# Own-block masks of a graph attention kernel made by one instruction a tile, and handed to TensorE in halves of a chunk

### What does this kernel compute?

```python
def _L0_gnn_ref(x, h0, a, temp, adj, l):
    feat_1 = x @ a[:Fdim]
    feat_2 = x @ a[Fdim:]
    e = jax.nn.leaky_relu(feat_1 + feat_2.T, ALPHA)
    att = jnp.where(adj > 0, e, NEG_INF)
    U = jax.nn.softmax(att, axis=1)
    P = 0.5 * U
    prop_u = U @ x
    rowsum = jnp.sum(U * P, axis=1)
    coe = jax.nn.sigmoid(temp)
    xi = x * rowsum[:, None]
    feat_odd = prop_u - xi
    feat_even = x + prop_u - xi
    feat = coe[2] * feat_odd + (1.0 - coe[2]) * feat_even
    sgn = jnp.sign(feat)
    mod = jnp.abs(feat)
    mod = jnp.where(mod > THRESH, mod - THRESH, 0.0)
    feat = mod * sgn
    pu = U @ feat
    feat_odd2 = feat - coe[3] * pu
    feat_even2 = pu + feat_odd2 * rowsum[:, None]
    feat_odd2 = coe[0] * feat_odd2 + (1.0 - coe[0]) * h0
    out = coe[1] * feat_even2 + (1.0 - coe[1]) * feat_odd2
    return out

h = jnp.maximum(_layernorm(x, axis=-1), 0.0)
x = x + _L0_gnn_ref(h, L0_gnn_h0, L0_gnn_a, L0_gnn_temp, adj, 1)
```

### What does the change do?

In own blocks VectorE no longer writes comparison bytes for its 5 tiles. `direct` makes the first mask of a tile from `f1row`, the threshold and the edge bytes in one instruction, (f1 > thr) min edge, which gives 1 or 0; `mask1_rest` makes it for the 3 tiles that ScalarE has compared. The second mask is made in halves of a chunk, and TensorE waits for each half before its tiles. Nothing is compared ahead for own chunks on VectorE. The byte of a mask becomes 1 in place of 8 in all blocks, and the sums that ScalarE takes out are scaled by 8.

```diff
--- before.py
+++ after.py
@@ -112,8 +112,9 @@
 LO = 2.0 ** 11
 
 CLASS_SCALE = 2.0 ** 100
-MASK_BYTE = 8.0
-MASK_BITS = 0x08080808
+MASK_BYTE = 1.0
+MASK_BITS = 0x01010101
+MASK_UP = 2.0 ** 3
 HOP1_M, HOP2_M = 2.0 ** 11, 2.0 ** 10
 ACT_K, ACT_K_B = 1, 3
 
@@ -292,7 +293,7 @@
 
         names = """const_done tr_done ht_done vdots_done f_sb a_in temp_in stats_done aggr_done ve_done seed_done rstd_chain nb_done relu_done own_done sum_done
             dots_done f_first f1_ps f1_sb f1_out a_row_in gm_chain gm_ps sig_e coef_chain z_done exp_done q_done q2_done v_done hi_done res_done
-            lo_done h_red h_sum edge_done cmp_done act_cmp_done mask_done pack_chain pack_done mm_done half_done  sums_out
+            lo_done half_masks h_red h_sum edge_done cmp_done act_cmp_done mask_done pack_chain pack_done mm_done half_done  sums_out
             post_chain post_done w2_done f_sum f_mean_done unpack_done step_done
             taken_done added_done comb_chain v_comb_chain comb_done v_comb_done final_done v_final_done""".split()
         S = {n: sem(n) for n in names}
@@ -612,8 +613,8 @@
                     act.wait_ge(S["mm_done"], block_end(b))
                 hs = slice(it // 2 * half, it // 2 * (half + 1))
                 high_part, low_part = hop1_parts(it, half)
-                act.activation(sums[:, b % 2, hs, :, :], high_part, ACT.Copy).then_inc(S["sums_out"], 1)
-                act.activation(low[:, hs, :, :], low_part, ACT.Copy, scale=1.0 / LO).then_inc(S["sums_out"], 1)
+                act.activation(sums[:, b % 2, hs, :, :], high_part, ACT.Copy, scale=MASK_UP).then_inc(S["sums_out"], 1)
+                act.activation(low[:, hs, :, :], low_part, ACT.Copy, scale=MASK_UP / LO).then_inc(S["sums_out"], 1)
 
             def take_unit(n):
 
@@ -627,7 +628,7 @@
                     act.wait_ge(S["added_done"], n)
                 if n >= 2:
                     act.wait_ge(*combined(n - 2))
-                for to, part, scale in zip(unit_sums(n), hop2_parts(n), (2.0, 2.0 / LO)):
+                for to, part, scale in zip(unit_sums(n), hop2_parts(n), (2.0 * MASK_UP, 2.0 * MASK_UP / LO)):
                     act.activation(to, part, ACT.Copy, scale=scale).then_inc(S["taken_done"], 1)
 
             b_out = 0
@@ -782,16 +783,39 @@
                     dve.tensor_scalar(cmp[:, c % 2, k * rows:(k + 1) * rows], f1row[:, b % 2, 0:rows], thr[:, j:j + 1],
                                       MASK_BYTE, ALU.is_gt, ALU.mult).then_inc(S["cmp_done"], 1)
 
-            def mask1(c):
-                dve.wait_ge(S["cmp_done"], compares(c + 1))
-                dve.wait_ge(S["act_cmp_done"], act_compares(c + 1))
-                dve.wait_ge(S["edge_done"], 2 * (c + 1))
+            def slot_free(c):
                 if c > THIRD:
                     dve.wait_ge(S["mm_done"], c - 2)
                 elif c == THIRD:
                     dve.wait_ge(S["post_done"], OB)
                 elif c >= 2:
                     dve.wait_ge(S["mm_done"], c - 1)
+
+            def direct(c, ks):
+
+                b, g, it, rows, jts = chunk(c)
+                for k in ks:
+                    if k == 0 and g == 0:
+                        dve.wait_ge(f1row_in[b % 2], 16 * (b // 2 + 1))
+                    if k % (jts // 2) == 0:
+                        dve.wait_ge(S["edge_done"], 2 * c + 1 + k // (jts // 2))
+                    cs, j = slice(k * rows, (k + 1) * rows), first_tile(c) + k
+                    dve.scalar_tensor_tensor(masks1[mask_slot(c)][:, cs], f1row[:, b % 2, 0:rows], thr[:, j:j + 1],
+                                             edge[:, c % 2, cs], ALU.is_gt, ALU.min).then_inc(S["cmp_done"], 1)
+
+            def mask1_rest(c):
+
+                rest_of = slice((JG_B - ACT_K_B) * IB_B, CH)
+                dve.wait_ge(S["act_cmp_done"], act_compares(c + 1))
+                dve.scalar_tensor_tensor(masks1[mask_slot(c)][:, rest_of].bitcast(U32), cmp[:, c % 2, rest_of].bitcast(U32),
+                                         MASK_BITS, edge[:, c % 2, rest_of].bitcast(U32), ALU.bitwise_and,
+                                         ALU.bitwise_and).then_inc(S["mask_done"], 1)
+
+            def mask1(c):
+                dve.wait_ge(S["cmp_done"], compares(c + 1))
+                dve.wait_ge(S["act_cmp_done"], act_compares(c + 1))
+                dve.wait_ge(S["edge_done"], 2 * (c + 1))
+                slot_free(c)
                 dve.scalar_tensor_tensor(masks1[mask_slot(c)].bitcast(U32), cmp[:, c % 2, :].bitcast(U32), MASK_BITS,
                                          edge[:, c % 2, :].bitcast(U32), ALU.bitwise_and, ALU.bitwise_and)\
                     .then_inc(S["mask_done"], 1)
@@ -801,6 +825,25 @@
                 dve.scalar_tensor_tensor(masks2[mask_slot(c)].bitcast(U32), edge[:, c % 2, :].bitcast(U32), MASK_BITS,
                                          masks1[mask_slot(c)].bitcast(U32), ALU.bitwise_and, ALU.bitwise_xor)\
                     .then_inc(S["mask_done"], 1)
+
+            def mask2_half(c, i):
+                hs = slice(i * CH // 2, (i + 1) * CH // 2)
+                return dve.scalar_tensor_tensor(masks2[mask_slot(c)][:, hs].bitcast(U32), edge[:, c % 2, hs].bitcast(U32),
+                                                MASK_BITS, masks1[mask_slot(c)][:, hs].bitcast(U32), ALU.bitwise_and,
+                                                ALU.bitwise_xor)
+
+            def own_masks(c):
+
+                slot_free(c)
+                direct(c, range(JG_B // 2))
+                dve.wait_ge(S["cmp_done"], compares(c) + JG_B // 2)
+                mask2_half(c, 0).then_inc(S["half_masks"], 1)
+                direct(c, range(JG_B // 2, JG_B - ACT_K_B))
+                mask1_rest(c)
+                dve.wait_ge(S["cmp_done"], compares(c + 1))
+                dve.wait_ge(S["mask_done"], 2 * c + 1)
+                dve.wait_ge(S["half_masks"], c - NCH2 + 1)
+                mask2_half(c, 1).then_inc(S["mask_done"], 1)
 
             chain = S["gm_chain"]
 
@@ -903,12 +946,16 @@
             value(2)
 
             for c in range(2, NCH1):
-                ahead = range(chunk(c + 1)[4]) if c + 1 < NCH1 else range(0)
-                mask1(c)
+                ahead = range(JG) if c + 1 < NCH2 else range(0)
+                if c < NCH2:
+                    mask1(c)
+                else:
+                    own_masks(c)
                 if c == 2:
                     rest(2)
                 compare(c + 1, ahead[:1])
-                mask2(c)
+                if c < NCH2:
+                    mask2(c)
                 if c == 2:
                     value(3)
                 compare(c + 1, ahead[1:])
@@ -1001,9 +1048,14 @@
             for c in range(NCH1):
                 b, g, it, rows, jts = chunk(c)
                 last_chunk = c + 1 == block_end(b)
-                pe.wait_ge(S["mask_done"], 2 * (c + 1))
+                if b < OB:
+                    pe.wait_ge(S["mask_done"], 2 * (c + 1))
                 parts = [range(it // 2), range(it // 2, it)] if last_chunk else [range(it)]
                 for tiles_of, k in ((part, k) for part in parts for k in range(jts)):
+                    if b >= OB and k == 0:
+                        pe.wait_ge(S["half_masks"], c - NCH2 + 1)
+                    if b >= OB and k == jts // 2:
+                        pe.wait_ge(S["mask_done"], 2 * (c + 1))
                     j = first_tile(c) + k
                     first, final = g == 0 and k == 0, last_chunk and k == jts - 1
                     if b == 0 and j in VALUE_STARTS:
```

### What does the profiler show before the change?

The page is one execution under the profiler, slowest core; times in us unless marked ns, Lnnn a source line. Parts: engine busy times, 40 slices in busy tenths (PEclk is TensorE's granted clock), DMA queues, the critical chain, the costliest instruction groups (busy, mean ns, idle before and its releaser), DMA issues.

```text
span 1049.9 us, 31313 instructions; the slowest of 8 cores (1038.9 to 1049.9 us)
## 1 busy us (share of the span) xinstructions
PE 823.5 (78%) x12525; PEld 806.6 (77%) x12525; DVE 861.6 (82%) x1349; ACT 755.9 (72%) x719; POOL 506.7 (48%) x619
## 2 busy tenths in 40 slices
PE   2966677758676766676879987979899999899783
PEld 2866677757666666675879987979899998899783
DVE  5998999797779678977999999798877978875556
ACT  4787899777867787778779887879787978830011
POOL 2440000880186018601858877684847584855500
PEclk9998899988889999898979999999999999999997
DMA  8997299999999999999999999999999999912021
GB/s 279 312 339 216 74 322 341 317 336 341 345 324 329 337 344 318 343 326 337 317 332 325 318 318 336 326 323 297 331 322 301 344 303 330 328 68 62 27 72 36
DMA packets 49479, 296.45 MB, mean 282 GB/s; under 512 B 5750, under 2 KB 8886, under 8 KB 15670
## 3 DMA queue, kind: packets, MB, share of 16 engines
q1 hardware_dynamic: 49334, 294.45, 85.4%
HBM read 288.36 MB, written 6.06 MB: 280 GB/s over the span
## 4 chain that ended last, share of the span: by engine, by line
DMA 36%; DVE 22%; ACT 15%; issue 12%; PE 11%; POOL 4%; DVEq 1%; SPq 0%; ACTq 0%; POOLq 0%
DMA adjb<-adj 34%; ACT edge L548 10%; DVE m L801 5%; DVE cmp L782 5%; DVE m L795 4%; PE acc L1021 3%; PE acc L1019 3%; PE acc L995 2%; PE acc L997 2%; ACT cmp L540 2%; DMA pk<-mask_scratch 1%; PE acc L968 1%; DVE h_own L801 1%; DVE h_own L795 1%; DVE um L718 1%
## 5 line engine op out<-in xcount | busy, mean ns | idle before, releaser
L1019 PE MATMUL acc<-w,m 128*128 128x132 f16 x3520 | 462.5, 229 | 157.7 <-DVE m L801 148.4
L548 ACT ACTIVATE edge<-adjb 128x2048 uint8<-128x2048 f32 x248 | 469.0, 1908 | 120.3 <-DMA adjb<-adj 120.0
L1019 PEld LDWEIGHTS acc<-w,m 128*128 128x128 fp8e4 x3520 | 364.9, 104 | 169.3 <-issue 169.1
L1021 PE MATMUL acc<-w,m 128*128 128x132 f16 x3520 | 462.8, 232 | 0.0
L1021 PEld LDWEIGHTS acc<-w,m 128*128 128x128 fp8e4 x3520 | 356.4, 101 | 0.0
L782 DVE TENSOR_SCALAR cmp<-f1row,nodes 128x512 uint8<-128x512 f32 (+1 forms) x512 | 353.6, 731 | 0.3 <-DVE small L814 0.2
L795 DVE SCALAR_TENSOR_TENSOR m<-cmp,edge 128x1024 uint32<-128x1024 uint32 x110 | 142.3, 1294 | 97.3 <-ACT edge L548 80.4
L540 ACT ACTIVATE cmp<-f1row,nodes 128x512 uint8<-128x512 f32 (+1 forms) x256 | 197.1, 822 | 24.1 <-DVE m L801 24.0
L1125 POOL TENSOR_TENSOR sums<-sums,low 128x528 f32<-128x528 f32 (+1 forms) x12 | 21.8, 1813 | 351.2 <-ACT low L616 351.2
L995 PE MATMUL acc<-w,m 128*128 128x128 f16 x1344 | 158.3, 222 | 9.4 <-issue 5.5
L997 PE MATMUL acc<-w,m 128*128 128x128 f16 x1344 | 158.3, 222 | 0.0
(11 more groups left out here) (184 smaller groups left out, 1138.0 us busy)
## 6 DMA issues: line engine op xcount, KB each, us to landing
adjb<-adj SPq DMA_DIRECT2D x248, 1024.0 KB, 16.9
w<-x SPq DMA_DIRECT2D x7, 1024.0 KB, 17.6
mask_scratch<-pk SPq DMA_DIRECT2D x19, 256.0 KB, 18.4
pk<-mask_scratch SPq DMA_DIRECT2D x19, 256.0 KB, 3.4
w<-adj SPq DMA_DIRECT2D x4, 1024.0 KB, 20.1
feat_own<-adj SPq DMA_DIRECT2D x2, 1024.0 KB, 26.8
pk<-adj SPq DMA_DIRECT2D x2, 1024.0 KB, 26.2
f1row<-f_scratch SPq DMA_DIRECT2D x4, 512.0 KB, 12.2
```

The lines of the kernel that those rows point to most:

```text
L548: act.activation(edge[:, c % 2, i % 2 * (CH // 2):(i % 2 + 1) * (CH // 2)], half_of(i), ACT.Relu, scale=CLASS_SCALE).then_inc(S["edge_done ...
L1019: pe.matmul(acc[:, i, 0:2 * W], masks1[mask_slot(c)][:, cs].bitcast(F8), w1[:, j, 0, :], start=first, stop=False, skip_group_check=True)
L1021: last = pe.matmul(acc[:, i, 2 * W:4 * W], masks2[mask_slot(c)][:, cs].bitcast(F8), w1[:, j, 1, :], start=False, stop=final, skip_group_ch ...
```

### What were the times without the change?

| | |
|---|---|
| median of 3 runs | 1049.7 us (1048.93 to 1052.15) |
| profiled execution | 1051.48 us, span of its slowest core 1049.9 us |
| spans of the 8 cores | 1038.9 to 1049.9 us |
| granted TensorE clock, mean | 0.937 on the slowest core |
| busy, share of the span | TensorE 78%, VectorE 82%, ScalarE 72%, GpSimd 48% |
| HBM read, written | 288.36 MB, 6.06 MB |
| chain that ended last | DMA 36%, VectorE 22%, ScalarE 15%, issue 12%, TensorE 11%, GpSimd 4% |

### What was expected?

It took transfers to set the pace (DMA 98% to 99% busy) and the end to follow TensorE's last wait for masks. With VectorE's work unchanged at 5.9 us a chunk, 1049.7 - 2.5 = 1047 us; predicted 1047.2 us, range 1040 to 1056.

### What happened to the run time?

The edit cost 2.2% of the run time.

The change made the kernel slower: the median went to 1074.1 us (1073.8 to 1074.3, 4 runs) beside 1050.7 us (1048.9 to 1052.2, 4 runs) for the kernel before, a ratio of 1.0223 with a 95% interval of 1.0205 to 1.0242. The slowest core's span is 1072.5 us where it was 1049.9 us. The granted clock of TensorE is as before (0.929 on that core, 0.937 before).

The account below looks back on a forecast made before the run.

Parts of the forecast that it names:

- that pace: Chunks 64 to 127, from about 500 us: chunks of 2.1 MB arrive every 6.7 us at 313 GB/s.
- the price of the new instructions: VectorE, own chunks: direct mask 0.67 us, first-mask remainder 0.48 us, second mask in halves 1.34 us; sum 5.2 us.
- The waits: VectorE, per chunk: two or three new waits on its own results, about 0.3 us each, bringing 5.2 to 5.9 us.
- its estimate of the latency: TensorE's last wait for masks: four direct tiles of about 0.85 us from 907.8 us and a half mask, work at 912.4 us.
- The trade in the quick stretches: VectorE: one mask pass saved is paid back, work hardly changes, though a compare took only 0.42 us in quick stretches.
- earlier hand-over: End of the kernel: second mask in halves gives TensorE work 2.5 us sooner, taken off the total time.
- the end of the loads: Tail of the kernel: loads end when they did before, and the rest of the tail is untouched.
- strongest rival: Own chunks: direct masks at 0.78 us bring VectorE to 6.5 us plus 0.7 packing, about 1058 us; slower given 0.28.
- the loss of the compares made ahead: VectorE, own chunks: no compares ahead of the edges any more; part of the slower case of about 1058 us.

### Why was the prediction wrong?

**What decided.** The change slowed the kernel by 2.2% (1050.7 to 1074.1 us) because it gives VectorE more work in each own chunk than fits between two loads: 6.5 us for the masks in place of 5.7 us, with 0.7 us of packing on top in both. Before, the loads set the pace and VectorE had some idle time; with the change VectorE sets it, and the last edge bytes are made at 958.0 us in place of 929.0 us. Making the compares of the old kernel with the new two-tensor instruction, with their order, whole masks and hand-over left as they were, cost 4.0%. Making them no longer ahead of the edges cost 0.1%, handing the second mask over in halves 0.2%, the smaller mask byte 0.1%, none of them clear of noise. With one tile of eight moved to ScalarE in the changed kernel no loss was left (ratio 0.998), though this was measured on another chip, on which the chunks came some 3% more slowly and the change itself was not run.

VectorE's work on the masks of one own chunk goes with the time. It is taken here as the busy time of VectorE's compares and mask instructions, group by group, between 560 and 930 us, divided by the number of chunks in that stretch (the compares or direct masks that VectorE made, by their number in a chunk). The ratio is to the kernel before on the same chip:

| kernel | mask work per own chunk, us | ratio to before |
|---|---|---|
| before | 5.7 | 1 |
| only the compares behind their edges | 5.6 | 1.001 |
| only the mask byte 1 | 5.6 | 1.001 |
| only the second mask in halves | 5.9 | 1.002 |
| the change, one tile moved to ScalarE | 5.9 | 0.998 |
| the change without halves | 6.2 | 1.012 |
| the change | 6.5 | 1.022 |
| compares by the two-tensor instruction | 7.2 | 1.040 |

Packing (36.3 us over 53 chunks before, 0.7 us each) comes on top, and in the change also 0.3 us a chunk of waiting ahead of the halves of the second mask, mostly for VectorE's own results. 6.5 + 0.7 + 0.3 = 7.5 us, and the traced pace is 370 us for 50 chunks, 7.4 us (the groups overlap a little, so the sum is a little high). Before, 5.7 + 0.7 = 6.4 us were under the pace of the loads. The prediction put that pace at 6.7 us a chunk, 2.1 MB at 313 GB/s; traced are 370 us for 53 chunks, 7.0 us, as the DMA engines moved 2.2 MB a chunk at 315 GB/s, the packed masks and other small transfers included. So up to about 5.9 us of mask work the time did not move, and above it did.

**The step that failed: the price of the new instructions.** The prediction forecast 1047 us, with VectorE's work unchanged at 5.9 us a chunk before and after. It put the direct mask at 0.67 us, half of the mean of an instruction twice as long, and scaled the short pieces of the masks the same way. Measured were 0.86 to 0.89 us for a direct mask, 0.73 to 0.86 us for the short piece of the first mask (0.48 us predicted) and 0.77 to 0.79 us for half of a second mask (0.67 us predicted). That makes about 5 x 0.88 + 0.77 + 2 x 0.79 = 6.8 us before waits, where 5.2 us were predicted (6.5 us in the table, where overlapping instructions of a group are not counted twice). The waits, put at 0.7 us, were 0.3 us. The scaled prices happen to be near those of quick stretches, which the new instructions reach only when GpSimd leaves them alone, and they were set against compares at the mean of all stretches. In its estimate of the latency the prediction itself took 0.85 us for a direct mask. Timeline of VectorE in the kernel after, first where GpSimd has only small work of 4 elements, then beside its large instructions:

```profile
869.04 2.73 DVE L803 SCALAR_TENSOR_TENSOR m<-f1row,nodes,edge 128x512 uint8<-128x512 f32 x4
871.88 0.69 DVE L831 SCALAR_TENSOR_TENSOR m<-edge,m 128x512 uint32<-128x512 uint32 x1
872.49 0.74 DVE L803 SCALAR_TENSOR_TENSOR m<-f1row,nodes,edge 128x512 uint8<-128x512 f32 x1
873.15 0.55 DVE L810 SCALAR_TENSOR_TENSOR m<-cmp,edge 128x384 uint32<-128x384 uint32 x1
...
874.49 2.73 DVE L803 SCALAR_TENSOR_TENSOR h_own<-f1row,nodes,edge 128x512 uint8<-128x512 f32 x4
```

```profile
513.68 6.11 DVE L803 SCALAR_TENSOR_TENSOR m<-f1row,nodes,edge 128x512 uint8<-128x512 f32 x4
519.89 1.56 DVE L831 SCALAR_TENSOR_TENSOR m<-edge,m 128x512 uint32<-128x512 uint32 x1
521.38 1.52 DVE L803 SCALAR_TENSOR_TENSOR m<-f1row,nodes,edge 128x512 uint8<-128x512 f32 x1
522.83 1.62 DVE L810 SCALAR_TENSOR_TENSOR m<-cmp,edge 128x384 uint32<-128x384 uint32 x1
```

In the first, the direct mask takes 2.73 / 4 = 0.68 us and the short piece 0.55 us. In the second all of them take 1.5 to 1.6 us, 384 words as much as 512. GpSimd over the same time:

```profile
516.25 1.53 POOL L1204 TENSOR_TENSOR t<-t 128x512 f32<-128x512 f32 x1
517.93 1.31 POOL L1205 TENSOR_TENSOR t<-h_own,small 128x512 f32<-128x512 f32 x1
519.38 1.52 POOL L1206 TENSOR_TENSOR t<-t 128x512 f32<-128x512 f32 x1
521.05 1.31 POOL L1207 TENSOR_TENSOR t<-h_mean,nodes 128x512 f32<-128x512 f32 x1
522.50 1.53 POOL L1208 TENSOR_TENSOR t<-t 128x512 f32<-128x512 f32 x1
```

Its instructions start every 1.45 to 1.7 us, and VectorE's every 1.45 to 1.8 us. In the kernel before VectorE was slower beside the same work of GpSimd too, the compares as well as the whole masks:

```profile
512.49 1.85 DVE L795 SCALAR_TENSOR_TENSOR m<-cmp,edge 128x1024 uint32<-128x1024 uint32 x1 [0.92 <-ACT edge L548]
514.27 1.26 DVE L782 TENSOR_SCALAR cmp<-f1row,nodes 128x512 uint8<-128x512 f32 x1
515.45 2.29 DVE L801 SCALAR_TENSOR_TENSOR m<-edge,m 128x1024 uint32<-128x1024 uint32 x1
517.67 5.26 DVE L782 TENSOR_SCALAR cmp<-f1row,nodes 128x512 uint8<-128x512 f32 x4
```

A compare took 1.3 us there and a mask of 1024 words 1.9 to 2.3 us, against 1.5 to 1.6 us for the short instructions of the change. So a mean over both kinds of stretch can't be halved for half the elements: beside GpSimd the shorter instruction saved much less than half. The Trainium skill's "SBUF — State Buffer", section "Who interferes with whom", says that a VectorE instruction with two inputs in SBUF contends with a GpSimd instruction that reads SBUF, that one in a two-port mode contends with GpSimd as well, and that the pair of ports they share is an exclusive lock. By that rule the two engines would take turns, one instruction each, and the trace fits it: four GpSimd instructions between 516.25 and 522.50 us, 1.56 us each, and VectorE at 1.5 us an instruction. That GpSimd's large instructions are the cause was not tried by an experiment of its own; the timelines show only that both go together.

**The trade in the quick stretches was seen, but counted for nothing.** The prediction noted that a compare takes 0.42 us at its best (1.67 us for four), and priced the direct mask at 0.67 us; 0.68 us was measured there (2.73 us for four). That is five times 0.26 us, 1.3 us a chunk, given away to save 0.68 us: the whole first mask cost 1.23 us, and its short remainder still costs 0.55 us. By these prices alone the change had to raise VectorE's work. Whole chunks show it. In the kernel before, with GpSimd idle, one chunk followed the other in 4.66 us:

```profile
880.00 1.23 DVE L795 SCALAR_TENSOR_TENSOR m<-cmp,edge 128x1024 uint32<-128x1024 uint32 x1 [0.31 <-DVE cmp L782]
881.14 0.48 DVE L782 TENSOR_SCALAR cmp<-f1row,nodes 128x512 uint8<-128x512 f32 x1
881.54 1.22 DVE L801 SCALAR_TENSOR_TENSOR m<-edge,m 128x1024 uint32<-128x1024 uint32 x1
882.68 1.67 DVE L782 TENSOR_SCALAR cmp<-f1row,nodes 128x512 uint8<-128x512 f32 x4
884.66 1.23 DVE L795 SCALAR_TENSOR_TENSOR m<-cmp,edge 128x1024 uint32<-128x1024 uint32 x1 [0.31 <-DVE cmp L782]
```

In the kernel after it took 5.45 us (869.04 to 874.49 us, above), 0.8 us more, and 0.8 us more is also the difference of the means, 6.5 against 5.7 us. Quick prices set against quick ones, or means against means, give the same answer. The prediction set a mean of the compares, 0.657 us, against nearly the quick price of the direct mask, 0.67 us, and so found no difference. The Trainium skill's "VectorE: DVE Perf Modes", section "Mode 2×_2P — use both read ports for one tensor", says that an instruction with one source tensor in fp32 makes two results a cycle and that one with a second tensor cannot; the trace agrees in kind, with 1.67 us for four of the one and 2.73 us for four of the other, a ratio of 1.6.

**The halves and their earlier hand-over.** The prediction gave TensorE its first tiles 2.5 us sooner and took 2.5 us off the time for it. With the second mask in halves and nothing else changed nothing was gained (ratio 1.002). On top of the direct masks they made it worse, from 1.012 to 1.022: 6.5 us of mask work a chunk in place of 6.2 us, and more waits of VectorE for its own results. A shorter latency to TensorE was worth nothing while each chunk as a whole came later. The prediction also kept the end of the loads where it was, and that fell with the pace: the last edges came 29 us later, of which TensorE, with less left to do behind them, gave back 6.4 us.

**The way to be slower that it named.** As its strongest rival the prediction described what happened, VectorE rising above the pace of the loads, and put it at 1058 us with the direct mask at 0.78 us. With 0.88 us and the dearer short pieces it came to 1074 us. The other half of that rival, the loss of the compares made ahead, had no effect that could be measured in the kernel before (ratio 1.001); on top of the dearer instructions it was not tried by itself.

### What carries over to other kernels?

One instruction in place of two is not always cheaper. Here a tile cost 0.42 us for its compare, with one source tensor, and 0.15 us as an eighth of the first mask, which handles four bytes as one number (1.23 us for eight tiles), 0.57 us together. The fused form goes number by number with two source tensors and cost 0.68 us. Compare the forms, not the count. When an engine is at 85% to 95% beside a bound of loads, add up its work per chunk with its waits and set it against the pace of the chunks. A few tenths of a microsecond decide whether a change is free or costs all of it times the chunks. Take the price of a shorter instruction from the quick and the slow stretches apart, not as a share of a mean over both, and never set a price of one kind against a price of the other.

### What was not expected of the hardware?

Beside GpSimd's 512-element instructions a VectorE instruction of 384 numbers took 1.62 us, one of 512 took 1.56 us and a direct mask 1.52 us, against 0.55, 0.69 and 0.68 us beside small GpSimd work. What the shortest instruction saves in elements was lost there. Weights of 1 in place of 8 as a mask byte changed neither the time (ratio 1.001) nor, as far as can be seen, the granted clock (0.924 to 0.941 on the cores of its runs, 0.918 to 0.943 on those of the kernel before on that chip).
